# A two-layer gated transformer block: the mask row spread by TensorE, late loads issued later, blankings on ScalarE, and new engine orders

**Profiler page.** The page is one execution under the profiler, slowest core; times in us unless marked ns, Lnnn a source line. Parts: engine busy times, 40 slices in busy tenths (PEclk is TensorE's granted clock), DMA queues, the critical chain, the costliest instruction groups (busy, mean ns, idle before and its releaser), DMA issues.

```text
span 130.0 us, 3481 instructions; the slowest of 8 cores (123.5 to 130.0 us)
## 1 busy us (share of the span) xinstructions
PE 120.4 (93%) x1406; PEld 81.7 (63%) x1406; DVE 92.5 (71%) x191; ACT 67.2 (52%) x109; POOL 19.2 (15%) x40
## 2 busy tenths in 40 slices
...
GB/s 103 129 156 166 168 167 172 161 169 227 233 191 259 246 3 8 0 5 0 5 0 5 0 0 3 0 5 0 0 5 0 5 0 0 5 0 0 40 0 40
DMA packets 4398, 8.69 MB, mean 67 GB/s; under 512 B 672, under 2 KB 2592, under 8 KB 4384
## 3 DMA queue, kind: packets, MB, share of 16 engines
...
## 4 chain that ended last, share of the span: by engine, by line
PE 84%; DMA 7%; ACT 4%; issue 2%; DVE 1%; ACTq 1%
PE psum L449 81%; DMA ctx<-in_ctx 7%; PE psum L537 2%; ACT masks L696 2%; ACT P L713 1%; ACT KT L683 1%; PE psum L611 0%; ACT wu L738 0%; DVE ql L776 0%; DVE att L947 0%; ACTq L412 0%; PE psum L582 0%; ACTq L425 0%; ACT xT L720 0%; ACT qh L670 0%
## 5 line engine op out<-in xcount | busy, mean ns | idle before, releaser
L866 DVE TENSOR_REDUCE mxw<-psum 128x4 f32<-128x1024 f32 x24 | 28.3, 1220 | 8.2 <-PE psum L449 8.2
L713 ACT ACTIVATE P<-psum 128x1024 f32<-128x1024 f32 x24 | 23.7, 1036 | 15.4 <-PE psum L449 15.4
L449 PE MATMUL psum<-masks,table 128*32 128x512 bf16 (+2 forms) x432 | 24.8, 360 | 0.0
L859 DVE TENSOR_SCALAR masks<-idx,tables 128x2048 bf16<-128x2048 bf16 (+2 forms) x27 | 18.3, 705 | 0.9 <-PE psum L449 0.9
L696 ACT ACTIVATE masks<-idx,ramp 128x2048 bf16<-128x2048 bf16 (+2 forms) x9 | 16.6, 1849 | 4.1 <-PE psum L449 4.1
L965 POOL TENSOR_TENSOR rstd<-rstd,mhalf 128x1 f32<-128x1 f32 x8 | 5.5, 687 | 87.5 <-DVE rstd L755 87.5
L449 PEld LDWEIGHTS psum<-masks,table 128*32 128x32 bf16 x432 | 10.1, 96 | 9.5 <-issue 2.1
L449 PE MATMUL psum<-P,V 128*32 128x256 f32 x192 | 13.3, 383 | 0.6 <-issue 0.6
L449 PE MATMUL psum<-P,ones 128*32 128x256 f32 x192 | 12.9, 379 | 0.0
L449 PE MATMUL psum<-warm 128*128 128x256 bf16 x40 | 8.9, 420 | 1.2 <-DVE warm L950 1.2
L884 DVE RECIPROCAL recip<-psum 128x256 f32<-128x256 f32 x4 | 7.0, 1757 | 4.1 <-PE psum L449 4.1
...
## 6 DMA issues: line engine op xcount, KB each, us to landing
idx<-in_indices POOLq DMA_DIRECT2D x6, 512.0 KB, 20.0
w<-in_L_ffn_w SPq DMA_DIRECT2D x2, 1024.0 KB, 17.0
...
```

The costliest lines, as they stand in the source:

```text
L449: return nc.tensor.matmul(o, l, r, start=start, stop=stop, skip_group_check=True)
L713: nc.scalar.activation(to, score_banks(name, b, k).rearrange("p j n -> p (j n)"), ACT.Exp, scale=L.scale).then_inc(probs_ready[i][b], 1)
L859: nc.vector.tensor_scalar(to, index, entry[:, k:k + 1], None, ALU.is_equal).then_inc(index_masks_ready["dve"], 1)
L866: nc.vector.tensor_reduce(to, score_banks(name, b, k).rearrange("p j (s t) -> p j s t", s=HALVES), AX.X, ALU.max, negate=True).then_inc(ma ...
```

**Starting point.**

- time before, median of 3 runs: 131.39 us (130.7 to 132.72)
- profiled execution: its own time, span of its slowest core: 131.72 us, 130.0 us
- spans of the 8 cores: 123.5 to 130.0 us
- granted TensorE clock, mean of a core: 0.970 to 1.000
- busy: TensorE, its weight loads, VectorE, ScalarE, GpSimd: 120.4, 81.7, 92.5, 67.2, 19.2 us
- chain that ended last: PE 84%, DMA 7%, ACT 4%, issue 2%, DVE 1%
- packets of DMA, bytes read by the core: 4398, 8.69 MB
- mask row load: size, issue to landing: 256 KB, 8.0 us
- index loads: size, median from issue to landing: 352 to 512 KB each, 20.0 us (of the six of 512 KB)

**Reference program.**

```python
def reference(x, ctx, mask, g_xattn, g_ffn, ...):        # x, ctx: (16, 128, 256) float32
    # 16 heads of 8 channels; mask is all ones here, but is computed with
    x = x + tanh(g_xattn[0]) * masked_attention(layernorm(x), ctx, mask, Wq, bq, Wk, bk, Wv, bv)
    # scores = LN(x) @ w_r; the best half of the 128 rows gets gelu(x @ w1 + b1) @ w2 + b2
    x = x + tanh(g_ffn[0]) * routed_mlp(layernorm(x), w_r, b_r, w1, b1, w2, b2)
    # 8 heads of 16 channels, keys and values are ctx itself
    x = x + tanh(g_xattn[1]) * gamma * attention(layernorm(x), ctx, ctx)
    # gate, up (688 x 256) and down (256 x 688) weights are lut[idx], a table of 16 numbers
    x = x + tanh(g_ffn[1]) * (silu(x @ lut[gate_idx].T) * (x @ lut[up_idx].T)) @ lut[down_idx].T
    return x
```

**Modification.**

- `mrow`: one DMA brings the mask row of both batches to one partition; TensorE multiplies a row of 128 ones with it, so that all 128 partitions hold it in PSUM, and ScalarE copies it to the buffer that `ktake`, `maskrows` and `maskany` read.
- `idx.0` waits until the first half of x has landed; GpSimd has two `pow` steps between `idx.0` and `idx.1`. `later` waits for chunk 2 of the indices, `w1` no longer waits for chunk 3 but stands behind `later`.
- `zeros`: ScalarE copies a broadcast zero into the three buffers. That for the maxima of the first attention holds one batch in place of two, so the second batch's maxima wait for the transposes of the first.
- The orders of TensorE, ScalarE, VectorE, GpSimd and SyncE are new. The orders' first parts and all other lines:

```diff
--- before.py
+++ after.py
@@ ORDER @@
     "pe": """
-        warm.12.0@0 warm.13.0@0 warm.14.0@0 warm.15.0@0 warm.16.0@0 warm.17.0@0 warm.18.0@0 warm.19.0@0 warm.20.0@0 warm.21.0@0 projk.0.0@0 val0.0.0@1
-        val0.1.0@2 projk.1.0@3 warm.22.0@4 warm.23.0@4 warm.24.0@4 warm.25.0@4 warm.26.0@1 warm.27.0@1 warm.28.0@1 warm.29.0@1 warm.30.0@1 warm.31.0@1
-        warm.32.0@1 warm.33.0@0 warm.34.0@2 warm.35.0@2 warm.36.0@2 warm.37.0@3 warm.38.0@0 warm.39.0@0 selk0.0.0@0 selk0.0.1@1 selk0.1.0@2
-        selk0.1.1@0 projq.0.0@1 lut.0.0@3 projq.1.0@4 selq0.0.0@1 selq0.0.1@0 lut.0.1 max0.0.0@6 max0.0.1@4 max0.0.2@0 selq0.1.0@2 lut.0.2 lut.0.3
...
+        warm.12.0@0 warm.13.0@0 warm.14.0@0 warm.15.0@0 warm.16.0@0 warm.17.0@0 warm.18.0@0 warm.19.0@0 warm.20.0@0 val0.0.0@0 projk.0.0@1 mrow.0.0@2
+        projq.0.0@0 val0.1.0@3 warm.21.0@4 warm.22.0@2 warm.23.0@2 warm.24.0@2 projk.1.0@2 warm.25.0@4 warm.26.0@4 warm.27.0@4 warm.28.0@4 warm.29.0@3
+        warm.30.0@3 warm.31.0@3 warm.32.0@3 warm.33.0@3 projq.1.0@3 warm.34.0@1 warm.35.0@1 warm.36.0@1 warm.37.0@1 warm.38.0@2 warm.39.0@1
+        selq0.0.0@2 selq0.0.1@0 lut.0.0@1 lut.0.1 selq0.1.0@3 selk0.0.0@2 selq0.1.1@0 selk0.1.0@3 max0.0.0@4 max0.0.1@6 selk0.1.1@2 lut.0.2 max0.0.2@4
...
     "act": """
-        ctx.0.0 first.0.0 ctx.1.0 gates.0.0 value0.0.0 value0.1.0 khigh.0.0 khigh.1.0 evk0.0.0 evk0.0.1 mask.0.3 qhigh.0.0 evk0.1.0 evk0.1.1 qhigh.1.0
...
+        ctx.0.0 first.0.0 ctx.1.0 zeros.0.0 zeros.0.1 zeros.0.2 gates.0.0 value0.0.0 mtake.0.0 qhigh.0.0 value0.1.0 mask.0.3 qhigh.1.0 khigh.0.0
...
     "dve": """
-        blank.0.0 cols.0.0 place.0.0 stats.0.0 stats.1.0 maskrows.0.0 ktake.0.0 ktake.1.0 maskany.0.0 krest.0.0 krest.1.0 table.0.0 scale.0.0 mask.0.0
...
+        blank.0.0 cols.0.0 place.0.0 stats.0.0 stats.1.0 scale.0.0 table.0.0 scale.1.0 ktake.0.0 ktake.1.0 qrest.0.0 mask.0.0 mask.0.1 krest.0.0
+        krest.1.0 qrest.1.0 maskrows.0.0 maskany.0.0 mask.0.2 mask.1.0 mask.1.1 max0.0.0 max0.0.1 max0.0.2 mask.1.2 add0.0.0 max0.0.3 mask.2.0
...
     "pool": """
-        ident.0.0 zeros.0.1 zeros.0.0 clear.0.0 idx.0.0 idx.1.0 idx.2.0 idx.3.0 idx.4.0 idx.5.0 idx.6.0 idx.7.0 idx.8.0 pow.0.0 zeros.0.2 ones.0.0
-        pow.1.0 pow.0.1 bias.0.0 pow.1.1 bias.1.0 pow.0.2 pow.1.2 pow.0.3 pow.1.3""",
+        ident.0.0 clear.0.0 ones.0.0 idx.0.0 pow.0.0 pow.1.0 idx.1.0 idx.2.0 idx.3.0 idx.4.0 idx.5.0 idx.6.0 idx.7.0 idx.8.0 pow.0.1 bias.0.0 pow.1.1
+        bias.1.0 pow.0.2 pow.1.2 pow.0.3 pow.1.3""",
     "sp": """
-        x.0.0 x.1.0 mrow.0.0 tables.0.0 near.0.0 later.0.0 w1.3.0 w2.0.0 v1.0.0""",
+        x.0.0 x.1.0 mrow.0.0 tables.0.0 near.0.0 later.2.0 w1.0.0 w2.0.0 v1.0.0""",
@@ -249,6 +249,7 @@
         place0 = sb("place0", [128, 4, BLOCKS, 128], F32R)
         neg_rows = sb("neg_rows", [128, NB, T], F32R)
         mrow = sb("mrow", [128, NB, T])
+        mrow_row, ones_row = sb("mrow_row", [1, NB, T]), sb("ones_row", [1, 128])
         anyrow = sb("anyrow", [128, NB])
         tg = sb("tg", [128, 4])
         tgx = sb("tgx", [128, 2])
@@ -287,7 +288,7 @@
         KT = sb("KT", [128, NB, BLOCKS, T], F32R)
         Q1 = sb("Q1", [128, NB, L1.BLOCKS, T])
         V = [sb(f"V{i}", [128, NB, HALVES, L.H, 32]) for i, L in enumerate(LAYERS)]
-        mxw = [sb(f"mxw{i}", [128, NB, L.BLOCKS, HALVES, 128]) for i, L in enumerate(LAYERS)]
+        mxw = [sb("mxw0", [128, BLOCKS, HALVES, 128]), sb("mxw1", [128, NB * L1.BLOCKS, HALVES, 128])]
         P = sb("P", [128, PROB_RING, 4, HALVES, T])
         recip, att = sb("recip", [128, NB, T]), sb("att", [128, NB, T])
         rs = sb("rs", [128, NB, 4])
@@ -306,7 +307,8 @@
         first_loaded, later_loaded = sem("first_loaded"), sem("later_loaded")
         tables_loaded, near_loaded = sem("tables_loaded"), sem("near_loaded")
         x_loaded, ctx_loaded = by_batch("x_loaded"), by_batch("ctx_loaded")
-        mrow_loaded = sem("mrow_loaded")
+        mrow_loaded, mrow_spread, mrow_taken = sem("mrow_loaded"), sem("mrow_spread"), sem("mrow_taken")
+        ones_row_set = sem("ones_row_set")
         mlp0_loaded = [sem("w1_loaded"), sem("w2_loaded")]
         indices_loaded = [sem(f"indices_loaded{c}") for c in range(NC)]
         warm_set, buffers_set = sem("warm_set"), sem("buffers_set")
@@ -365,6 +367,8 @@
                 return q_in_place[b][k], 1
             if name == "lut":
                 return chunk_placed, b + 1
+            if name == "mrow":
+                return mrow_taken, 1
             return {
                 "projk": (k_taken, b + 1), "projq": (q_rest_ready, b + 1), "val0": (values_ready, b + 1),
                 "rank": (router_steps[b], 5), "turnx1": (x1_taken, b + 1), "turnx3": (x3_taken, b + 1),
@@ -418,15 +422,15 @@
                 for n in (1, 2):
                     engine.dma_start(near[32 * n:128, n - 1, :], a["tables"][0:128 - 32 * n, TABLES_AT["lut"]]).then_inc(near_loaded, 16)
             elif name == "later":
+                engine.wait_ge(indices_loaded[b], 16)
                 engine.dma_start(later[:, :], a["later"]).then_inc(later_loaded, 16)
             elif name == "x":
                 engine.dma_start(xin[:, b, :], a["x"][b]).then_inc(x_loaded[b], 16)
             elif name == "ctx":
                 engine.dma_start(ctx0[:, b, :], a["ctx_2048"][b]).then_inc(ctx_loaded[b], 16)
             elif name == "mrow":
-                engine.dma_start(mrow[:, :, :], a["mrow"].unsqueeze(0).to_broadcast([128, NB, T])).then_inc(mrow_loaded, 16)
+                engine.dma_start(mrow_row[:, :, :], a["mrow"].unsqueeze(0)).then_inc(mrow_loaded, 16)
             elif name == "w1":
-                engine.wait_ge(indices_loaded[b], 16)
                 engine.dma_start(w1[:, :, :], a["L0_ffn_w1"].rearrange("(k p) n -> p k n", p=128)).then_inc(mlp0_loaded[0], 16)
             elif name == "w2":
                 engine.dma_start(w2[:, :, :], a["L0_ffn_w2"].rearrange("(k p) n -> p k n", p=128)).then_inc(mlp0_loaded[1], 16)
@@ -471,6 +475,12 @@
                     pe.wait_ge(warm_set, 1)
                     o = free_bank(name, b, k)
                     mm(o[:, 0:T], warm[:, 0:128], warm[:, 0:T])
+                elif name == "mrow":
+
+                    pe.wait_ge(mrow_loaded, 16)
+                    pe.wait_ge(ones_row_set, 1)
+                    o = free_bank(name, b, k)
+                    mm(o[:, :], ones_row[:, :], mrow_row[:, :, :].rearrange("p b t -> p (b t)")).then_inc(mrow_spread, 1)
                 elif name == "projk":
                     pe.wait_ge(first_loaded, 16)
                     pe.wait_ge(ctx_loaded[b], 16)
@@ -534,7 +544,7 @@
                     pe.wait_ge(ident_set, 2)
                     pe.wait_ge(maxima_ready[i][b], 2 * k + 2)
                     for s in range(HALVES):
-                        last = nc.tensor.transpose(o[:, 128 * s:128 * s + 128], mxw[i][:, b, k, s, :], ident[:, :])
+                        last = nc.tensor.transpose(o[:, 128 * s:128 * s + 128], mxw[i][:, (NB * b + k) if i else k, s, :], ident[:, :])
                     last.then_inc(shift_turned[i][b], 1)
                 elif name in ("exp0", "exp1"):
 
@@ -662,7 +672,16 @@
             def step(name, b, k):
                 i = int(name[-1]) if name[-1] in "01" else 0
                 L = LAYERS[i]
-                if name == "gates":
+                if name == "zeros":
+
+                    act.wait_ge(warm_set, 1)
+                    to = (mxw[0][:, :, :, :].rearrange("p k s c -> p (k s c)"), V[0][:, :, :, :, :].rearrange("p b s h d -> p (b s h d)"),
+                          mxw[1][:, :, :, :].rearrange("p k s c -> p (k s c)"))[k]
+                    nc.scalar.copy(to, warm[:, 0:1].to_broadcast([128, to.shape[1]])).then_inc(zeros_set[k], 1)
+                elif name == "mtake":
+                    act.wait_ge(mrow_spread, 1)
+                    nc.scalar.copy(mrow[:, :, :].rearrange("p b t -> p (b t)"), bank("mrow", 0, 0)[:, :]).then_inc(mrow_taken, 1)
+                elif name == "gates":
                     act.wait_ge(first_loaded, 16)
                     nc.scalar.activation(tg[:, :], gates[:, 0:4], ACT.Tanh).then_inc(gates_ready, 1)
                 elif name == "qhigh":
@@ -768,7 +787,7 @@
                     nc.vector.tensor_scalar(xn[k][:, b, :], x[:, b, :], *two).then_inc(norm_steps[k][b], 2)
                 elif name == "ktake":
                     dve.wait_ge(k_projected, b + 1)
-                    dve.wait_ge(mrow_loaded, 16)
+                    dve.wait_ge(mrow_taken, 1)
                     nc.vector.scalar_tensor_tensor(out=kf[:, b, :], in0=bank("projk", b, 0)[:, 0:T], scalar=bqk[:, 1:2], in1=mrow[:, b, :],
                                                    op0=ALU.add, op1=ALU.mult).then_inc(k_taken, 1)
                 elif name == "qrest":
@@ -862,7 +881,9 @@
                     dve.wait_ge(zeros_set[2 * i], 1)
                     blk = k // 2
                     at = SHIFT0 if i == 0 else SHIFT1[blk]
```

(39 more changed lines are left out.)

8 lines of the change are left out of this document (added).

**Effect.** New time over old: 0.9691, so faster.

The kernel after takes 127.3 us (median of 4 runs, 126.62 to 127.52), the kernel before 131.33 us (median of 4, 130.7 to 132.72). The ratio is 0.9691, with a 95% interval of 0.9644 to 0.9737: faster by 3.1%. Some executions of a program on all 8 cores take some per cent longer at a lower clock; the ratios leave them out. The profiled execution took 127.35 us, the span of its slowest core was 125.6 us.

The account below looks back on a forecast made before the run. Load waits bound the first 24 us, TensorE the rest. Terms 2.0 + 2.5 + 2.0 - 0.8 - 1.0 gave first scores 4.7 us earlier, taken as 4 us at the end: 127.4 us, range 124.5 to 130.5.

Parts of the forecast that it names:

- That loads bound the start: First 24 us: the kernel waits for loads, VectorE 1.99 us for the mask row, TensorE 3.23 us for the context's second half.
- Zero matmuls shrink by half, 2 us: Start, TensorE: 4.05 us of zero matmuls before the keys' rests can shrink by perhaps half, 2 us, as queries come early.
- Blankings delay the values by 1 us: Start, ScalarE: 4096 blanked columns add some 3.7 us, mostly before it has work, but make the values about 1 us late.
- The mask row's matmul: Start, TensorE: one added matmul of 512 columns, about 0.8 us, plus its copy.
- First scores 4.7 us earlier: End of the start: the sum 2.0 + 2.5 + 2.0 - 0.8 - 1.0 brings the first scores 4.7 us earlier.
- What the start gains reaches the end, and nothing else does: Behind the first scores: TensorE is the limit, busy 10.00 of 10 us, so the start's gain reaches the end nearly whole.
- 4 us at the end: Whole kernel: of 4.7 us gained at the first scores, 4 us remain, since VectorE was already full after 25 us.
- The rival, late masks of chunk 0 in front of the keys: VectorE, start: chunk 0 lands at 18 us or later, first scores about 26 us, time 134 us; slower by over 2%: 0.05.

**Why the prediction was right.**

The forecast was 127.4 us with 124.5 to 130.5; 127.3 us was measured.

**The cause.** The median core starts its first scores 2.2 us earlier (20.9 to 18.7 us) and takes 1.25 us less behind them (107.0 to 105.75 us). The start comes from the loads: the mask row is a load of 2 KB in place of 256 KB, so that the context and the table behind it land sooner, and eight of the nine index loads are held back. GpSimd's power steps ahead of those eight are what the new orders need to keep that start. The stretch behind it comes from the new orders of the other engines, mostly because score steps that use different strips of rows stand side by side on TensorE. With the new loads, blankings and GpSimd list but the old orders of the other three engines the kernel took 128.94 us (ratio 0.9877), with first scores at 18.5 us and 107.1 us behind them. With the new orders alone it took 133.6 us (ratio 1.0251), with first scores at 22.9 us. So the orders gain only on top of the loads: they put x and the table first, and with the old loads both come late.

**That loads bound the start: right.** The mask row's load was what made the second half of the context late: that half landed 7.1 to 8.5 us after its issue on seven cores before, 7.0 to 7.7 us with the 256 KB load put back into the new kernel, and 4.3 to 5.2 us after the change. Holding the index loads back had no part in that; with all nine issued first, the half landed in 4.5 to 5.5 us on seven cores. What the prediction didn't name is the table (20 KB) and its `near` rows (two shifted copies of its numbers, 2.5 KB together), which stand on VectorE ahead of queries and keys in the new orders. VectorE waits 2.65 + 0.96 us for them on the slowest core with the 256 KB load put back (first scores 0.9 us later in the median), and 2.4 + 4.6 us with all nine index loads issued from 2.1 us on. That last kernel took 133.63 us, with first scores at 23.6 us; with the table, the masks of chunk 0 and the first two lookups moved behind queries and keys, they came at 17.15 us. The kernel before issued its index loads from 4.85 us on, so this wait is one that the new kernel would have without the hold, and not one that the old kernel had. The Trainium skill, in "DMA: Bandwidth & Descriptors", section "Queues, rings and completion order", says that a DMA engine takes turns between its queue rows, one whole packet at a time; the traces agree in so far as loads of 1.5 and 1.0 KB on SyncE's queue took 7.5 to 12.4 us with nine index loads on GpSimd's queue from 2.1 us on, and 3.5 to 4.4 us after the change, with one of them issued by then.

**What the prediction left out: GpSimd's list.** The new list runs the layer norm's two power steps, one column each, between the first and the second index load. With the indices held for x but issued in one block, the power steps behind them, the kernel took 130.07 us: first scores at 21.1 us in the median in place of 18.7. The old orders didn't need this: there the powers were done by 12.7 us on the slowest core, and the two halves of x were normalised at 16.73 and 17.71 us.

**Zero matmuls shrink by half, 2 us: too large.** All 40 are still there, and took 8.9 us before and 7.4 us after in all on the slowest cores, 7.7 and 7.2 us on the median core. The 18 of 4.05 us have become 19 of 1.06 + 1.20 + 0.82 = 3.1 us, 1 us less, and a part of it is the clock: it was 0.50 from 10 to 15 us before and 0.82 after on the slowest cores. The prediction has no term for the clock, though on five of the 8 cores it fell in the start before, and on two after.

**Blankings delay the values by 1 us: they didn't.** 3.97 us on ScalarE were forecast as 3.7, and the value copies began 0.1 us later than before. The mask row's matmul took 1.12 us, not 0.8, a figure for which the prediction gave no row.

**First scores 4.7 us earlier: 4.54 us on the slowest cores, 2.2 us in the median.** The sum was made from the worst core's rows, whose start (23.4 us) was 2.5 us behind the median's. On the slowest cores the errors cancelled: 1.0 us too much for the zero matmuls, 0.9 us too much charged for the values.

**What the start gains reaches the end, and nothing else does: the step that failed.** The gain does reach the end: the stretch behind the first scores was 105.7 to 105.85 us in four kernels whose first scores came at 18.7 to 23.6 us. But the prediction gave the new orders behind the start nothing, on the ground that TensorE showed 10.00 of 10 us there. A busy TensorE can still be short of its best: a score step alone took 1.13 us and two of different strips side by side 1.16 us. With one such pair of the kernel after taken apart, and nothing else changed, the stretch behind the first scores took 1.0 us more on the median core, though the kernel's time, 127.33 us, doesn't show it. The Trainium skill, in "TensorEngine Tiling (Array Packing)", section "Key Properties", says that different tiles can load weights and multiply in parallel; the traces agree, with these two numbers.

**4 us at the end: partly luck.** The forecast took 0.7 us of the start's gain off because VectorE was full; TensorE's waits behind the first scores were 5.2 us before and 5.05 us after, so no such loss shows. The time fell by 4.03 us. The spans of the slowest cores fell by 4.4 us, all of it ahead of their first scores; the two medians add up to 2.2 + 1.25 = 3.45 us. By the median core, the orders' 1.25 us, which the forecast didn't have, made up for a start that gained less than it had.

What stays open is how the orders' 1.25 us divide, and how the mask row's load and the held indices divide the 2.2 us. One pair accounts for 1.0 us. On the median core the first attention's 64 score matmuls ahead of exp went from 5.6 to 5.0 us and the lookups from 24.8 to 24.1 us, while the last layer's down product went from 6.3 to 6.9 us. Only pairs of the second attention were tried. The other way round, one pair put together in the old orders, the stretch grew to 107.75 us: the fourth step then waited 0.46 us for its banks and stood alone, and the clock fell on three cores.

**The rival, late masks of chunk 0 in front of the keys: it came on three cores, and small.** The prediction had the chunk landing at 18 us or later and the first scores at 26 us. It was issued at about 4 us and landed 6.0 to 8.3 us later. On cores 1, 2 and 7 that was too late: VectorE waited 0.55 to 1.30 us for it, with the keys' rests behind the masks, and the first scores came at 18.7 and 18.8 us, where the three other cores whose clock didn't fall had them at 16.9 to 17.2 us. So this wait, about 1.7 us between the two groups, is a part of why the median core's start gained only 2.2 us. No run took the masks of chunk 0 alone from in front of the keys.
